# A graph aggregation laid out anew: loads land in the low parts' memory, x is normalised behind the group's first chunk, constants load last

## The chip, the cores and the metric

One Trainium2 chip, eight cores, one program on all of them at once. Each core computes its own 512 rows of the result from its own 512 rows of the adjacency matrix; the node features x and x2 and all the weights are the same for every core. The metric is the device time of the slowest core in microseconds, as the median of several executions. Before the change it is 91.55 us (three executions: 91.18, 91.55 and 91.73 us).

## The reference, cut to what matters

```python
def layernorm(x):  return (x - mean(x)) / sqrt(var(x) + 1e-5)      # over 128 features
def conv(x, a, eps, W, b):                                         # three layers
    ax = a @ x;  h = ax + (1 + eps) * ax                           # a: 4096 x 4096, x: 4096 x 128
    for i in range(3):  h = relu(h @ W[i].T + b[i])
    return h
x = x + concat(conv(layernorm(x), adj, ...W1), conv(x2, adj, ...W2)) @ Wm.T + bm
x = x + moe(layernorm(x))     # shared MLP + 4 experts, softmax gates, best two kept
```

All of it is float32. The two products `adj @ layernorm(x)` and `adj @ x2` are nearly all of the arithmetic.

## The kernel before, in words

**Splitting.** TensorE multiplies float32 operands fast only in the type `fp32r`, which keeps fewer bits. So each operand is split: the high part is the number rounded to fp32r, the low part is the number less its high part, and a product is the sum of three matmuls: `z_hi*adj_hi` (L808), `z_lo*adj_hi` (L811), `z_hi*adj_lo` (L814). "z" is the stationary side: node features, either layernorm(x) (branch 0, `agg[0]`) or x2 (branch 1, `agg[1]`). The adjacency matrix is the moving side, 512 columns wide (one column for each of the core's rows).

**Tiling.** The 4096 nodes are 32 tiles of 128 nodes. Two tiles of the adjacency matrix are a chunk (512 KB), so there are 16 chunks; four tiles of x and of x2 (256 KB each) are a group, so there are 8 groups of two chunks. The first `CUT` = 6 chunks are transferred and split as two pieces of 512 columns, the others whole. A chunk costs 12 matmuls: 2 tiles, 2 branches, 3 products. In the last two chunks every matmul is cut into two halves of 256 columns, so that the rest of the kernel can start with the first half of the rows.

**Who does what.** SyncE issues every DMA in program order. The raw data lands in rings: `adj_raw` has 8 slots, x and x2 have 3 slots each in `work`; a load into a used slot waits until its splits are done. ScalarE (ACT) makes `adj_hi` from `adj_raw` (L429), the x2 high part for groups 0 to 2 (L417), normalises x into `ztmp` with one activation per tile (L440, scale `rstd`, bias `shift`) and rounds it to `z_hi` (L451, two tiles at a time). VectorE (DVE) makes `adj_lo` (L542), the moments of x (L548, L554), the x2 high part from group 3 on (L567), and z's low part (L581); in group 0 it also normalises two tiles (L560). GpSimd (POOL) turns the moments into `rstd` and `shift` (L365, L388, L371, L394) and makes the x2 low part (L376) from group 1 on.

**Order.** Each engine's order is written out by hand, one group after the other. On TensorE a group is: branch 1 over both chunks, then branch 0 over both chunks. The moments of group g+1 are taken on DVE while group g is split. A hand-written table then sets the order of the rest on each engine (here called the tail: the convolution layers, the merge, the second layernorm, gates, experts, output; two halves of the rows interleaved). The tail's tables are the same in both kernels. TensorE does ten throw-away matmuls on zeros before its first real one (L819, `WARM_UP`).

**Constants.** `cst`, `bcol`, `bbc`, `brow` are loaded behind group 3, the weights, the second experts' weights and `own_x` at the end. ACT rounds the first-layer weights (L478), POOL takes their low part (L397) and adds a bias to `own_x` (L403).

## Time and profile before

| | |
|---|---|
| median of three executions | 91.55 us |
| the profiled execution's own time | 90.64 us |
| its span, slowest core (core 1) | 88.8 us |
| spans of the eight cores | 86.5 to 88.8 us |
| TensorE busy / weight loads busy | 87% / 66% of the span |
| DVE / ACT / POOL busy | 63% / 58% / 40% |
| DMA: bytes, mean over the span | 14.79 MB, 166 GB/s |
| transfers end | about 52 us after the start |

The span is the time from the first to the last instruction of one core. The profiled execution took 1.84 us more than its span, and 0.91 us less than the median execution. Busy shares average over two very different stages: an aggregation until about 59 us, in which DMA, ACT, DVE and POOL feed TensorE, and a tail without transfers. A busy TensorE in this profile is not TensorE at its peak, since the ends of its matmuls are modelled: the pace is read from the distance between the starts of successive matmuls.

### The profile page before, as it was taken

To read this page: it belongs to the slowest core of one execution; us is meant where nothing else is said; L and a number is where in the kernel's file an instruction comes from. 1 tells how busy PE (TensorE), PEld (TensorE's weight loads), DVE (VectorE), ACT (ScalarE), POOL (GpSimd) and SP (SyncE) were. 2 spreads that over 40 slices of the span, in tenths; PEclk is the share of its full clock that TensorE was granted. 3 is DMA by queue.
4 is the path that set the end of the run, shared out by engine and by line. 5 is a ranking of instruction groups with operands and counts; after the bars stand their busy time and mean duration, and the time that the engine had idled before them with its cause. 6 is when DMAs were issued, how large, how long until landed. Compare 5 with 4: busy or idle time off the path is not lost.

```text
span 88.8 us, 1264 instructions; the slowest of 8 cores (86.5 to 88.8 us)
## 1 busy us (share of the span) xinstructions
PE 77.5 (87%) x376; PEld 59.1 (66%) x376; DVE 56.1 (63%) x191; ACT 51.8 (58%) x107; POOL 35.9 (40%) x55
## 2 busy tenths in 40 slices
PE   4950999999999979899996997499999999999960
PEld 1300777888868668588665686398995598876750
DVE  1161979849996569997399990413367485746250
ACT  6024797699980789942999803941222509497300
POOL 5043009958469753589550695084001203000000
PEclk9999999999999999999999999965999999999999
DMA  1989999999879999999999300000000000000011
GB/s 30 260 137 291 294 341 325 348 322 319 217 202 333 296 361 286 355 319 328 345 368 302 132 11 0 0 7 0 0 0 0 0 0 0 4 0 7 0 59 59
DMA packets 6659, 14.79 MB, mean 166 GB/s; under 512 B 878, under 2 KB 1532, under 8 KB 6524
## 3 DMA queue, kind: packets, MB, share of 16 engines
q1 hardware_dynamic: 6652, 14.71, 54.0%
q8 instruction: 3, 0.05, 0.2%
q14 instruction: 4, 0.03, 0.1%
HBM read 14.44 MB, written 0.26 MB: 166 GB/s over the span
## 4 chain that ended last, share of the span: by engine, by line
PE 28%; DMA 22%; DVE 14%; POOL 14%; ACT 14%; issue 3%; SPq 2%; POOLq 0%; ACTq 0%
DMA adj_raw<-in_adj_dram 22%; POOL rstd L371 7%; ACT work L440 7%; PE banks L859 5%; DVE adj_lo L542 4%; PE banks L958 3%; POOL neg_mean L388 3%; ACT z_hi L451 3%; ACT adj_hi L429 3%; DVE z_lo L581 3%; PE banks L925 3%; DVE stats L548 2%; PE banks L873 2%; PE banks L808 2%; PE banks L888 2%
## 5 line engine op out<-in xcount | busy, mean ns | idle before, releaser
L808 PE MATMUL banks<-adj_hi,z_hi 128*128 128x512 f32 (+1 forms) x72 | 29.5, 409 | 6.8 <-ACT adj_hi L429 3.0
L814 PE MATMUL banks<-adj_lo,z_hi 128*128 128x512 f32 (+1 forms) x72 | 27.7, 385 | 0.0
L811 PE MATMUL banks<-adj_hi,z_lo 128*128 128x512 f32 (+1 forms) x72 | 27.7, 384 | 0.0
L808 PEld LDWEIGHTS banks<-adj_hi,z_hi 128*128 128x128 f32 x72 | 14.6, 203 | 13.3 <-DVE z_lo L581 5.5
L542 DVE TENSOR_TENSOR adj_lo<-adj_raw,adj_hi 128x512 fp32r<-128x512 f32 (+1 forms) x22 | 19.8, 933 | 3.6 <-ACT adj_hi L429 3.4
L429 ACT ACTIVATE adj_hi<-adj_raw 128x512 fp32r<-128x512 f32 (+1 forms) x22 | 17.5, 818 | 5.1 <-DMA adj_raw<-in_adj_dram 5.1
L440 ACT ACTIVATE work<-work,shift,rstd 128x128 f32<-128x128 f32 x30 | 13.1, 483 | 9.8 <-POOL shift L394 9.8
L482 ACT ACTIVATE work<-banks,bcol 128x256 f32<-128x256 f32 x22 | 9.7, 476 | 11.6 <-PE banks L859 7.9
L814 PEld LDWEIGHTS banks<-adj_lo,z_hi 128*128 128x128 f32 x72 | 14.4, 200 | 2.6 <-DVE adj_lo L542 0.2
L811 PEld LDWEIGHTS banks<-adj_hi,z_lo 128*128 128x128 f32 x72 | 14.5, 202 | 2.3
L376 POOL TENSOR_TENSOR z_lo<-work,z_hi 128x512 fp32r<-128x512 f32 x7 | 9.1, 1293 | 12.2 <-DVE z_hi L567 6.5
L371 POOL TENSOR_TENSOR rstd<-var,mhalf 128x4 f32<-128x4 f32 (+1 forms) x10 | 12.9, 1293 | 0.2
L581 DVE TENSOR_TENSOR z_lo<-work,z_hi 128x256 fp32r<-128x256 f32 x16 | 8.3, 522 | 7.3 <-ACT z_hi L451 7.3
L365 POOL TENSOR_TENSOR var<-mv,eps 128x4 f32<-128x4 f32 (+1 forms) x10 | 2.8, 281 | 20.8 <-DVE mv L554 20.8
L548 DVE BATCH_NORM_STATS2 stats<-work 128x6 f32<-128x128 f32 x36 | 7.9, 278 | 3.9 <-DMA work<-in_x_dram 3.8
L859 PE MATMUL banks<-work,w_plain 128*128 128x256 f32 x28 | 8.7, 426 | 0.2
L451 ACT ACTIVATE z_hi<-work 128x256 fp32r<-128x256 f32 x16 | 6.7, 418 | 0.5
L859 PEld LDWEIGHTS banks<-work,w_plain 128*128 128x128 f32 x28 | 5.1, 210 | 1.5 <-ACT work L482 0.7
L664 DVE TENSOR_SCALAR work<-banks,bcol 128x256 f32<-128x256 f32 x6 | 2.9, 478 | 4.8 <-PE banks L859 4.8
L819 PE MATMUL banks<-idle 128*128 128x512 bf16 x10 | 4.4, 631 | 1.2 <-DVE idle L609 1.2
L388 POOL TENSOR_TENSOR neg_mean<-zero,mv 128x4 f32<-128x4 f32 x8 | 5.2, 648 | 0.0
L958 PE MATMUL banks<-w_plain,work 128*128 128x128 f32 x24 | 3.7, 287 | 0.0
(86 smaller groups left out, 78.3 us busy)
## 6 DMA issues: line engine op xcount, KB each, us to landing
adj_raw<-in_adj_dram SPq DMA_DIRECT2D x10, 512.0 KB, 11.1
work<-in_x_dram SPq DMA_DIRECT2D x16, 256.0 KB, 9.1
adj_raw<-in_adj_dram SPq DMA_DIRECT2D x12, 256.0 KB, 8.6
w_plain<-in_weights_dram SPq DMA_DIRECT2D x1, 1152.0 KB, 11.3
x_bias<-in_own_x_dram SPq DMA_DIRECT2D x1, 256.0 KB, 13.3
out_dram<-y SPq DMA_DIRECT2D x2, 128.0 KB, 2.0
cst<-in_consts_dram SPq DMA_DIRECT2D x1, 201.0 KB
w_exp<-in_w_exp_dram SPq DMA_DIRECT2D x1, 128.0 KB, 13.4
```

The source lines that it names most:

```text
L371: nc.gpsimd.tensor_tensor(rstd[:, slot, ts], var[:, slot, ts], mhalf[:, ts], ALU.pow).then_inc(rstd_sem, 1)
L429: nc.scalar.activation(adj_hi[:, c % SPLIT_RING, cols], adj_raw[:, c % RAW_RING, cols], ACT.Copy).then_inc(adj_hi_ready, 1)
L440: last = nc.scalar.activation(ztmp[:, g % 2, tile_cols(t)], x_slot(g)[:, tile_cols(t)], ACT.Identity, scale=rstd[:, g % 2, t:t + 1], bias= ...
L451: nc.scalar.activation(z_hi[:, nodes, 0:P], by_tile(ztmp[:, g % 2, cols]), ACT.Copy).then_inc(z_hi_ready, 1)
L482: return nc.scalar.activation(dst, src, ACT.Relu, bias=bcol[:, bias_col:bias_col + 1])
L542: nc.vector.tensor_tensor(adj_lo[:, c % SPLIT_RING, cols], adj_raw[:, c % RAW_RING, cols], adj_hi[:, c % SPLIT_RING, cols].bitcast(F32), A ...
L548: last = nc.vector.bn_stats(stats[:, slot, t, :], src[:, tile_cols(t)])
L581: nc.vector.tensor_tensor(z_lo[:, nodes, 0:P], by_tile(ztmp[:, g % 2, cols]), z_hi[:, nodes, 0:P].bitcast(F32), ALU.subtract).then_inc(z_l ...
L808: nc.tensor.matmul(dst, zh, ah, start=start, stop=False)
L811: nc.tensor.matmul(dst, zl, ah, start=False, stop=False)
L814: return nc.tensor.matmul(dst, zh, al, start=False, stop=stop)
L859: return nc.tensor.matmul(dst, wtile(w_plain, k), rhs, start=start, stop=stop)
```

## The change

The arithmetic stays. What differs:

- **Memory.** There are no rings for raw data. Raw x, raw x2 and the raw adjacency matrix each have a place for every group and chunk, and this place is the memory of the low part: `z_raw` is `z_lo` under another type, `adj_raw` is `adj_lo`. The low part is written over the raw data, and x is normalised in place. No load waits for anything. The ring of `adj_hi` grows from 4 to 6 chunks. The branch becomes an outer dimension of z.
- **Loads.** x is loaded two groups ahead and x2 one, between the chunks. The constants go behind the last chunk, then the weights in two parts (the convolutions' and the merge's first, with a semaphore of their own), then `own_x`, then the second experts' weights.
- **ACT.** All of x2's high parts, all normalising (four tiles in one go behind the group's first chunk) and one rounding per group. It no longer rounds the first-layer weights.
- **DVE.** All low parts, x2's included; moments two groups ahead; no x2 high parts, no normalising in the aggregation. The setup of small constants follows the last low part.
- **POOL.** Only the moments' last steps during the aggregation; then it rounds the first-layer weights itself.
- **TensorE.** Groups 0 and 1 by branch as before; from group 2 on it takes both branches of one chunk, then the next chunk. 13 warm-up matmuls for 10, and 2 throw-away ones behind each tile of chunk 0 in branch 1 (`BRIDGE`). 4 chunks are cut in pieces, not 6.

```diff
-        z_hi = sb("z_hi", [P, NODES, 2 * P], F32R)
-        z_lo = sb("z_lo", [P, NODES, 2 * P], F32R)
-        adj_raw = sb("adj_raw", [P, RAW_RING, CCOLS])
-        adj_hi = sb("adj_hi", [P, SPLIT_RING, CCOLS], F32R)
-        adj_lo = sb("adj_lo", [P, SPLIT_RING, CCOLS], F32R)
+        def shared_home(name, raw_name, shape):
+            sb(f"{name}_home", shape)
+            offset = nc.sbuf_base - 4 * math.prod(shape[1:])
+            return (nc.alloc_sbuf_tensor_at(raw_name, shape, F32, offset=offset),
+                    nc.alloc_sbuf_tensor_at(name, shape, F32R, offset=offset))
+        z_hi = sb("z_hi", [P, 2, NODES, P], F32R)
+        z_raw, z_lo = shared_home("z_lo", "z_raw", [P, 2, NODES, P])
+        adj_hi = sb("adj_hi", [P, HI_RING, CCOLS], F32R)
+        adj_raw, adj_lo = shared_home("adj_lo", "adj_raw", [P, CHUNKS, CCOLS])
...
         @block.sync
+            load_x(0)
+            load_x2(0)
+            load_chunk(0)
+            load_chunk(1)
+            load_x(1)
+            load_x2(1)
+            load_chunk(2)
+            load_x(2)
+            load_chunk(3)
+            load_x2(2)
+            load_x(3)
+            for g in range(BY_BRANCH, XG):
+                load_chunk(CPG * g)
+                if g + 2 < XG:
+                    load_x(g + 2)
+                load_chunk(CPG * g + 1)
+                if g + 1 < XG:
+                    load_x2(g + 1)
+            (bbc, bcol, brow, cst, conv weights, other weights, own_x, w_exp2)
...
         @block.gpsimd
-                if g > 0:
-                    split_x2(g)
-                if g >= 2:
-                    pool.wait_ge(ln_done, ln_count(g - 2, 1))
...
+            pool.wait_ge(weights_landed, 32)
+            nc.gpsimd.tensor_copy(first_hi[:], w_plain[:, W_FIRST * P:W_COLS]).then_inc(first_hi_ready, 1)
...
         @block.scalar
+            def normalise_x(g):
+                act.wait_ge(shift_ready, g + 1)
+                for t in range(T):
+                    rows = z_raw[:, 0, T * g + t, :]
+                    last = nc.scalar.activation(rows, rows, ACT.Identity, scale=rstd[:, g, t:t + 1],
+                                                bias=shift[:, g, t:t + 1])
+                last.then_inc(ln_done, 1)
...
+            for g in range(BY_BRANCH, XG):
                 split_chunk(CPG * g)
+                normalise_x(g)
+                split_z(g)
+                if g + 1 < XG:
+                    split_x2(g + 1)
                 split_chunk(CPG * g + 1)
+            act.wait_ge(const_landed, 64)      # then sel
...
         @block.vector
+            for g in range(BY_BRANCH, XG):
                 split_chunk(CPG * g)
+                if g + 2 < XG:
+                    x_stats(g + 2)
+                    x_moments(g + 2)
+                split_z(g)
                 split_chunk(CPG * g + 1)
+                if g + 1 < XG:
                     split_x2(g + 1)
+            setup()
...
         @block.tensor
-                if c == 0 and k == 0 and v == 1:
-                    pe.wait_ge(*x2_lo_signal(0))
+                if v == 1 and k == 0 and c % CPG == 0:
+                    pe.wait_ge(x2_lo_ready, c // CPG + 1)
...
+            for g in range(BY_BRANCH):
+                for c in range(CPG * g, CPG * (g + 1)):
+                    for k in range(CW):
+                        aggregate(agg[1], c, 1, k, everything, start=(c == 0 and k == 0), stop=False)
+                        if c == 0:
+                            keep_warm(BRIDGE)
+                pe.wait_ge(z_lo_ready, g + 1)
+                for c in range(CPG * g, CPG * (g + 1)):
+                    for k in range(CW):
+                        ins = aggregate(agg[0], c, 0, k, everything, start=(c == 0 and k == 0), stop=False)
+                    ins.then_inc(adj_used, 1)
+            for c in range(CPG * BY_BRANCH, CHUNKS - LAST):
+                pe.wait_ge(adj_lo_ready, ready(c))
                 for v in (1, 0):
+                    if v == 0:
+                        pe.wait_ge(z_lo_ready, c // CPG + 1)
+                    for k in range(CW):
+                        ins = aggregate(agg[v], c, v, k, everything, start=False, stop=False)
+                ins.then_inc(adj_used, 1)
...
-            pe.wait_ge(weights_landed, 32)
+            pe.wait_ge(conv_weights_landed, 16)
```

**ACT at the start of the program.** Before: (L417 is x2's high part, L429 a piece of the adjacency matrix, L451 a rounding of normalised x, L440 normalising)

```order
L417 ACTIVATE z_hi<-work 128x4x128
L429 ACTIVATE adj_hi<-adj_raw 128x512 x4
L451 ACTIVATE z_hi<-work 128x2x128
L440 ACTIVATE work<-work,shift,rstd 128x128 x2
L451 ACTIVATE z_hi<-work 128x2x128
L417 ACTIVATE z_hi<-work 128x4x128
L429 ACTIVATE adj_hi<-adj_raw 128x512 x4
```

and with the change (L375, L380, L402 and L395 do these four things):

```order
L375 ACTIVATE z_hi<-z_raw 128x512
L380 ACTIVATE adj_hi<-adj_raw 128x512
L395 ACTIVATE z_raw<-z_raw,shift,rstd 128x128 x4
L380 ACTIVATE adj_hi<-adj_raw 128x512
L402 ACTIVATE z_hi<-z_raw 128x512
L380 ACTIVATE adj_hi<-adj_raw 128x512 x2
L375 ACTIVATE z_hi<-z_raw 128x512
L380 ACTIVATE adj_hi<-adj_raw 128x512 x4
```

Group 0's four tiles are now all normalised by ACT, between the first and the second piece of chunk 0; before, all four pieces of the first two chunks came first.

**DVE from its first low part on.** Before: (L614 and L581 are low parts of x2 and x, L542 of the adjacency matrix, L560 normalising, L548 to L554 the moments)

```order
L614 TENSOR_TENSOR z_lo<-work,z_hi 128x4x128
L542 TENSOR_TENSOR adj_lo<-adj_raw,adj_hi 128x512 x2
L560 TENSOR_SCALAR work<-work,mv,rstd 128x128 x2
L542 TENSOR_TENSOR adj_lo<-adj_raw,adj_hi 128x512 x2
L581 TENSOR_TENSOR z_lo<-work,z_hi 128x2x128 x2
L548 BN_STATS stats<-work 128x6 x4
L552 COPY waiter<-stats 128x1
L554 BN_AGGR mv<-stats 128x2 x4
```

and with the change (L535 and L540 are x2's and x's low part, L494 and L500 the adjacency matrix's, L525 to L511 the moments):

```order
L535 TENSOR_TENSOR z_lo<-z_raw,z_hi 128x512
L494 TENSOR_TENSOR adj_lo<-adj_raw,adj_hi 128x512 x3
L525 BN_STATS stats<-z_raw 128x6 x4
L509 COPY waiter<-stats 128x1
L511 BN_AGGR mv<-stats 128x2 x4
L494 TENSOR_TENSOR adj_lo<-adj_raw,adj_hi 128x512
L540 TENSOR_TENSOR z_lo<-z_raw,z_hi 128x512
L535 TENSOR_TENSOR z_lo<-z_raw,z_hi 128x512
```

The moments of group 1 now stand ahead of the fourth low part, which is chunk 1's second piece, and x2's low part of group 1 has come over from POOL.

**DVE in a later group.** Before, a whole group (the low part of x in two halves around the next group's moments, and x2's high part L567):

```order
L542 TENSOR_TENSOR adj_lo<-adj_raw,adj_hi 128x1024 x2
L567 CAST z_hi<-work 128x4x128
L548 BN_STATS stats<-work 128x6 x4
L581 TENSOR_TENSOR z_lo<-work,z_hi 128x2x128
L552 COPY waiter<-stats 128x1
L554 BN_AGGR mv<-stats 128x2 x4
L581 TENSOR_TENSOR z_lo<-work,z_hi 128x2x128
```

and with the change, group 2 and the start of group 3:

```order
L500 TENSOR_TENSOR adj_lo<-adj_raw,adj_hi 128x1024
L525 BN_STATS stats<-z_raw 128x6 x4
L509 COPY waiter<-stats 128x1
L511 BN_AGGR mv<-stats 128x2 x4
L540 TENSOR_TENSOR z_lo<-z_raw,z_hi 128x512
L500 TENSOR_TENSOR adj_lo<-adj_raw,adj_hi 128x1024
L535 TENSOR_TENSOR z_lo<-z_raw,z_hi 128x512
L500 TENSOR_TENSOR adj_lo<-adj_raw,adj_hi 128x1024
```

The moments taken here belong to the group after the next one; before they were the next group's.

## Rows read from the trace of the kernel before

**Rows 1.** The page's first line.
```profile
span 88.8 us, 1264 instructions; the slowest of 8 cores (86.5 to 88.8 us)
```
**Rows 2.** Windows of core 1, then core 5: stretch and length, busy us, PEclk, DMA.
```profile
14.00:56.00 42.00, 38.95 (x169) 30.09 (x167) 33.11 (x101) 30.28 (x59) 27.38 (x35) 1.00 0.84 269
56.00:62.00 6.00, 5.26 (x25) 4.70 (x26) 2.12 (x5) 2.88 (x7) 3.05 (x2) 0.72 0.01 3
...
56.00:62.00 6.00, 5.68 (x39) 5.27 (x40) 2.59 (x7) 3.27 (x7) 3.07 (x2) 1.00 0.01 3
```
**Rows 3.** Waits of TensorE: total us, times, longest.
```profile
PE banks L808 <- DVE z_lo L581: 2.9, 5, 1.5
PE banks L808 <- DVE adj_lo L542: 0.8, 1, 0.8
```
**Rows 4.** Timeline of TensorE: start, duration, line, [idle before].
```profile
8.71 0.77 PE L808 MATMUL banks<-adj_hi,z_hi 128*128 128x512 f32 x1 [3.03 <-ACT adj_hi L429]
...
13.96 0.41 PE L808 MATMUL banks<-adj_hi,z_hi 128*128 128x512 f32 x1
...
22.22 0.39 PE L808 MATMUL banks<-adj_hi,z_hi 128*128 128x512 f32 x1
...
24.71 0.39 PE L814 MATMUL banks<-adj_lo,z_hi 128*128 128x512 f32 x1
...
53.52 0.28 PE L811 MATMUL banks<-adj_hi,z_lo 128*128 128x256 f32 x1
...
54.72 0.28 PE L814 MATMUL banks<-adj_lo,z_hi 128*128 128x256 f32 x1
56.49 0.39 PE L808 MATMUL banks<-adj_hi,z_hi 128*128 128x256 f32 x1 [1.49 <-DVE z_lo L581]
...
58.64 0.41 PE L808 MATMUL banks<-adj_hi,z_hi 128*128 128x256 f32 x1
```
**Rows 5.** The chain of waits, in order of time, behind the aggregation.
```profile
60.13 1.71 PE banks L859 x4
...
62.58 0.86 PE banks L859 x4
```
**Rows 6.** Timeline of ACT.
```profile
7.93 1.31 ACT L429 ACTIVATE adj_hi<-adj_raw 128x512 fp32r<-128x512 f32 x2 [2.97 <-DMA adj_raw<-in_adj_dram]
...
14.87 0.63 ACT L429 ACTIVATE adj_hi<-adj_raw 128x512 fp32r<-128x512 f32 x1 [0.62 <-DMA adj_raw<-in_adj_dram]
...
19.95 2.18 ACT L429 ACTIVATE adj_hi<-adj_raw 128x512 fp32r<-128x512 f32 x4
22.04 0.86 ACT L440 ACTIVATE work<-work,shift,rstd 128x128 f32<-128x128 f32 x2
...
44.52 1.99 ACT L429 ACTIVATE adj_hi<-adj_raw 128x1024 fp32r<-128x1024 f32 x2
```
**Rows 7.** Timeline of DVE.
```profile
12.97 0.86 DVE L548 BATCH_NORM_STATS2 stats<-work 128x6 f32<-128x128 f32 x4
...
14.23 2.01 DVE L542 TENSOR_TENSOR adj_lo<-adj_raw,adj_hi 128x512 fp32r<-128x512 f32 x3
...
20.60 2.50 DVE L542 TENSOR_TENSOR adj_lo<-adj_raw,adj_hi 128x512 fp32r<-128x512 f32 x4
...
38.16 2.35 DVE L542 TENSOR_TENSOR adj_lo<-adj_raw,adj_hi 128x1024 fp32r<-128x1024 f32 x2
```
**Rows 8.** Timeline of POOL: the moments' last steps, groups 0 and 5; a subtraction.
```profile
5.57 0.48 POOL L365 TENSOR_TENSOR var<-mv,eps 128x4 f32<-128x4 f32 x1 [3.92 <-DVE mv L554]
...
7.31 0.20 POOL L394 TENSOR_TENSOR shift<-neg_mean,rstd 128x4 f32<-128x4 f32 x1
...
38.07 0.23 POOL L365 TENSOR_TENSOR var<-mv,eps 128x4 f32<-128x4 f32 x1 [0.77 <-DVE mv L554]
...
41.52 0.20 POOL L394 TENSOR_TENSOR shift<-neg_mean,rstd 128x4 f32<-128x4 f32 x1
...
58.02 1.83 POOL L397 TENSOR_TENSOR first_lo<-w_plain,first_hi 128x768 fp32r<-128x768 f32 x1 [3.40 <-ACT first_hi L478]
```
**Rows 9.** The page's DMA rate in 40 slices of 2.22 us.
```profile
GB/s 30 260 137 291 294 341 325 348 322 319 217 202 333 296 361 286 355 319 328 345 368 302 132 11 0 0 7 0 0 0 0 0 0 0 4 0 7 0 59 59
```

More of the change, by code:

```diff
@@ L1 @@
+import math
 from contextlib import ExitStack
@@ L22 @@
 CW = 2
-RAW_RING = 8
-SPLIT_RING = 4
-PIECE_RING = 3
+HI_RING = 6
 LAST = 2
-ACT_X2 = 3
-CUT = 6
-WARM_UP = 10
+CUT = 4
+BY_BRANCH = 2
+WARM_UP = 13
+BRIDGE = 2
 LN_EPS = 1e-5
@@ L141, in gnn_moe_kernel @@
         work = sb("work", [P, 9, ROWS])
-        ztmp = work[:, 7:9, :]
         x1, ln_x1 = work[:, 7, :], work[:, 8, :]
@@ L167, in gnn_moe_kernel @@
         zero = sb("zero", [P, T])
-        neg_mean = sb("neg_mean", [P, 2, T])
-        shift = sb("shift", [P, 2, T])
+        neg_mean = sb("neg_mean", [P, XG, T])
+        shift = sb("shift", [P, XG, T])
         waiter = sb("waiter", [P, 1])
@@ L317, in load_chunk @@
                 if c < CUT:
-                    for k, landed in enumerate((cut_landed[c], adj_landed[c])):
-                        sp.dma_start(adj_raw[:, c, k * ROWS:(k + 1) * ROWS],
-                                     adj[:, c * CCOLS + k * ROWS:c * CCOLS + (k + 1) * ROWS]).then_inc(landed, 16)
-                    return
-                if c >= RAW_RING:
-                    sp.wait_ge(adj_hi_ready, ready(c - RAW_RING))
-                    sp.wait_ge(adj_lo_ready, ready(c - RAW_RING))
@@ L432, in normalise_x @@
-            def normalise_x(g, part):
-                if part == 0 or g == 0:
-                    act.wait_ge(shift_ready, g + 1)
-                if g >= 2:
-                    act.wait_ge(z_lo_ready, z_count(g - 2, part))
-                for t in part_tiles(part):
-                    last = nc.scalar.activation(ztmp[:, g % 2, tile_cols(t)], x_slot(g)[:, tile_cols(t)], ACT.Identity,
-                                                scale=rstd[:, g % 2, t:t + 1], bias=shift[:, g % 2, t:t + 1])
-                last.then_inc(ln_done, 1)
@@ L444, in split_z @@
-            def split_z(g, part):
-                if g == 0 and part == 0:
-                    act.wait_ge(ln_dve, 1)
-                else:
-                    act.wait_ge(ln_done, ln_count(g, part))
-                nodes, cols = z_tiles(g, part)
-                nc.scalar.activation(z_hi[:, nodes, 0:P], by_tile(ztmp[:, g % 2, cols]), ACT.Copy
-                                     ).then_inc(z_hi_ready, 1)
+                act.wait_ge(x2_landed[g], 16)
+                nc.scalar.activation(x_rows_of(z_hi, 1, g), x_rows_of(z_raw, 1, g), ACT.Copy).then_inc(x2_hi_ready, 1)
@@ L814, in aggregate, with keep_warm @@
                 return nc.tensor.matmul(dst, zh, al, start=False, stop=stop)
+            def keep_warm(n):
+                for _ in range(n):
+                    nc.tensor.matmul(banks[:, 7, :], idle[:, 0:P], idle[:], start=True, stop=True)
             pe.wait_ge(idle_ready, 1)
-            for _ in range(WARM_UP):
-                nc.tensor.matmul(banks[:, 7, :], idle[:, 0:P], idle[:], start=True, stop=True)
-            pe.wait_ge(*x2_hi_signal(0))
+            keep_warm(WARM_UP)
+            pe.wait_ge(x2_hi_ready, 1)
@@ L821, in _ @@
             everything = slice(0, ROWS)
-            for g in range(XG):
-                chunks = [c for c in range(CPG * g, CPG * (g + 1)) if c < CHUNKS - LAST]
-                for v in (1, 0):
-                    for c in chunks:
-                        if v == 0:
-                            pe.wait_ge(z_lo_ready, z_count(g, c - CPG * g))
-                        elif c >= CUT:
-                            pe.wait_ge(adj_lo_ready, ready(c))
-                        if v == 1 and c == CPG * g and g > 0:
-                            pe.wait_ge(*x2_lo_signal(g))
-                        for k in range(CW):
-                            ins = aggregate(agg[v], c, v, k, everything, start=(c == 0 and k == 0), stop=False)
-                        if v == 0:
-                            ins.then_inc(adj_used, 1)
+            for g in range(BY_BRANCH):
[9 more added lines that the diff above has]
+                    ins.then_inc(adj_used, 1)
```

254 lines of the change are left out of this document (108 added, 146 removed).

## The prediction

> **What bounds the kernel now.** I read the spans first, then the windows, TensorE's waits, its timeline, and the timelines of the engines that feed it. The span is 88.8 us [rows 1]. From 14 to 56 us TensorE is busy for 38.95 of 42 us at a granted clock of 1.00, while DMA moves 269 GB/s on average [rows 2], though it shows 319 to 348 GB/s wherever nothing holds it back [rows 9]. What TensorE waits for there is mostly the low part of x, 2.9 us in five waits, and once `adj_lo` [rows 3]. So the aggregation is a TensorE stream with holes, and the holes come from the engines that prepare its operands.
>
> The timeline gives the stream's size. Between the starts at 22.22 and 24.71 us lie 11 matmuls of 512 columns: 0.226 us each; between 53.52 and 54.72 lie 10 of 256 columns: 0.12 us each [rows 4]. Branch 0 of group 0 starts at 13.96 us. By then 12 of the full matmuls are done (14 chunks x 12 = 168 in all); 156 are left, x 0.226 = 35.3 us, and 24 halved ones, x 0.12 = 2.9 us. Without holes the aggregation of the first half would end at 13.96 + 38.2 = 52.2 us. It ends at 58.64 us, where the second half's first matmul starts [rows 4]. **Holes: 6.4 us**, with the restart of the pipeline behind each. The 12 matmuls before 13.96 took 5.25 us, 0.44 us each [rows 4]: that is the pace at 1.2 GHz, half of the other.
>
> Behind the longest hole (54.72 to 56.49 us) core 1's clock falls: 0.72 on average in 56 to 62 us, where core 5, with the same program, has 1.00 [rows 2]. In the chain four convolution matmuls take 1.71 us at 60.13 and the next four 0.86 us at 62.58 [rows 5]. The stretch from 58.64 to 61.84 (60.13 + 1.71) is six aggregation matmuls and those four; at full clock it would be 6 x 0.12 + 0.86 = 1.6 us. **The low clock costs 1.6 us** on such a core.
>
> **The change, part by part.**
>
> *Loads.* The same bytes, with no wait in SyncE's queue. The first nine transfers bring the same amounts in the same order but for x before x2 in group 1. To place later ones I count pieces of 256 KB: chunk 3's first piece was the 11th, and ACT waited for it until 14.87 us [rows 6]; now it is the 12th, as x of group 2 stands ahead of it. At 325 GB/s (between 319 and 348 [rows 9]) a piece is 0.8 us. That puts chunk 3 complete (13th) at 16.5, chunk 4 (17th) at 19.7, chunk 5 at 22.1, chunk 6 at 24.6, the last chunk (48th) at 44.7, the constants near 47, the convolution weights near 49, the rest near 52 us. A group is 1.5 MB, 4.85 us, against 24 x 0.226 = 5.4 us on TensorE: transfers stay ahead, with growing slack.
>
> *ACT.* One piece costs 0.53 us (four from 19.95 to 22.04), a whole chunk 1.0, two normalisings 0.86 [rows 6]; rounding four tiles of z or x2 is as large as a piece. A group is 1.0 + 1.7 + 0.55 + 0.55 + 1.0 = 4.8 us, under 5.4. At the start: first piece done 8.5 (as before [rows 6]), four normalisings until 10.2, second piece 10.75, z 11.3, chunk 1 at 11.8 and 12.35, x2 13.0, chunk 2 13.6 and 14.6, chunk 3 16.2 and 17.0.
>
> *DVE.* A piece's low part is 0.62 us, a whole chunk's 1.17; moments 1.26 us from the first to the next work (12.97 to 14.23) [rows 7]. A group is 2 x 1.17 + 1.26 + 2 x 0.62 = 4.85 us, again under 5.4. At the start: first piece 9.25, then it waits for ACT, second 11.4, third 12.5, moments of group 1 until 13.7, fourth 14.35, x of group 0 15.0, x2 15.6, chunk 2 16.3 and 16.9, moments 18.1, chunk 3 18.7 and 19.35, moments 20.55, x of group 1 21.2, x2 21.8, chunk 4 23.0.
>
> *TensorE, first groups.* Branch 0 of group 0 can start at 15.05 instead of 13.96: **1.1 us later**, since ACT now normalises before the second piece and DVE takes moments before the fourth. The four bridging matmuls, and three more at the start, lie in time in which operands are missing and cost nothing as long as those waits stand; without them they would cost 4 x 0.23 to 4 x 0.44 us. Branch 0 ends 17.8, branch 1 of group 1 20.5, and branch 0 waits for x of group 1: start 21.25, **a hole of 0.7 us**.
>
> *TensorE, from there.* 132 full matmuls and the 24 halved ones: 29.8 + 2.9 = 32.7 us, so 53.95 us without further holes. For holes, the closest race is group 2: chunk 4's low part is there at 23.0, needed at 24.0.
>
> *POOL.* The last steps of the moments took 1.94 us in group 0 (5.57 to 7.51) and 3.65 us in group 5 (38.07 to 41.72), where DVE subtracted at the same time [rows 8]; in the kernel before, the long form lies inside the holes, since ACT waits for it. Now the moments are two groups ahead. Only in groups 1 and 2 is it near: at 3.65 us group 2's is ready at 21.9, where ACT would want it at 21.3 and chunk 5's low part then comes 0.3 us late. I add **0.4 us**: the end is 54.35 us, against 58.64: **4.3 us gained**. If POOL's steps run at the short length this term is 0.
>
> *Setup and tail.* The constants' setup on DVE and `sel` on ACT follow the last low part near 49.5 us and are done by 51.5, under TensorE's stream until 54. The first-layer weights on POOL: a copy I bound by 0 and by the subtraction of the same size, 1.83 us [rows 8], and take as 1.8; with that subtraction and the bias it is over near 57, and its first user on the path is the merge, behind six dependent layers of the first half's convolutions: nothing. With no long hole ahead of it, the clock should not fall behind the aggregation, which gives back **1.6 us** on core 1. The rest of the tail, 88.8 - 61.84 = 26.96 us, is unchanged.
>
> *A rule that speaks against a denser stream.* The rows show eight cores with TensorE over 90% busy for 42 us at 1.00 [rows 2]. The Trainium skill (TensorE: Matmul & The Clock Gate, section Seeing it yourself) says that a die goes to 13/16 of the clock soon after a third core on it starts dense matmuls; by it the 32.7 us would be some 7.5 us longer, an estimate from that page. The trace disagrees so far.
>
> **Sum.** Span: 54.35 + 1.6 + 26.96 = 82.9 us. With the 1.84 us around it 84.7 us, against the profiled execution's 90.64. The median stands 0.91 us above that execution, so I predict **85.6 us**.
>
> **Rivals.**
>
> *The clock in the first groups.* From 8.6 to 15 us TensorE gets 16 matmuls, and waits near 10, 13 and 14.5 us. It was such a sparse stretch, 54.7 to 57.7 us, that preceded the low clock in rows 2. If the clock is low at 15 us, 8 to 12 matmuls cost 0.44 instead of 0.226 us: 1.7 to 2.6 us, which nothing gives back: 87.3 to 88.2 us. Against it: five of these microseconds are full if the matmuls start slow, as they did before. Chance 0.22.
>
> *A feeder becomes the bound.* ACT's and DVE's groups are 0.55 us shorter than TensorE's, but they pass work to each other six times a group. If each hand-over costs 0.2 us, a group takes 6.0 us, and six groups give 3.6 us more holes: 89.2 us. Against it: back-to-back splits in the rows show such gaps only with a wait. Chance 0.08.
>
> *The transfer queue, slower than before.* TensorE's tail, even its remaining aggregation matmuls, now waits for constants and convolution weights at the end of the queue. Up to there it is 13.4 MB, and some 1.3 had come by 8 us. The forecast breaks even with before if these land at 60.5 us, that is at (13.4 - 1.3 + 0.7) / 52.5 = 244 GB/s, 0.7 being what was in flight when a piece landed. Two slices of before are at 202 and 217 [rows 9], with the constants' small packets and held loads. If all eight cores' unheld queues ran at 230, the weights would land at 63.7 us: 94.8 us. For it only those slices; all the others between 6.7 and 48.8 us, at 286 or more, speak against. Chance 0.04.
>
> *A lower clock under the denser stream.* A full matmul at the lower level costs 0.21 us more, so 28 of them eat the gain; 45 (a quarter of the stream) would give 95 us. The Trainium skill's rule above names such a limit. Chance 0.03.
>
> *Nothing gained*, because the holes come from hand-overs that stay, or reappear before the tail: 91.5 us. Chance 0.03.
>
> The forecast itself has 0.60, with its own range 84.0 to 87.0: below by the 0.4 and 0.7 us that need not come, and about half a microsecond of scatter; above by 1.4 us of further small holes. The range for 8 in 10 reaches through the clock rival: **84.0 to 88.5 us**. A measurement of this kernel tells about 1% (0.9 us) from no change. Faster by over 1%: 0.60 + 0.22 + 0.08 less a little for worse versions of the last = 0.89. Within 1%: 0.05. Slower: 0.06.
>
> **What would show it.** The waits of TensorE for z_lo after 22 us should be near nothing; starts of successive matmuls 0.226 us apart through all group boundaries; branch 0 of group 0 starting near 15 us and group 1's near 21.3; the second half's first matmul near 54 us; DMA at 320 GB/s or more without the dip at 22 to 27 us, the last chunk landing by 45; a clock of 1.00 in the six microseconds behind the aggregation on all cores. The prediction is wrong if ACT waits for `shift` beyond group 2, if the clock is low after 15 us, or if TensorE's first tail wait is for the weights.

## The result, and the profile after

| | before | changed |
|---|---|---|
| median | 91.37 us (90.88 to 91.73, 4 executions) | 85.05 us (84.08 to 85.65, 4 executions) |
| ratio, 95% interval | | 0.923 (0.914 to 0.932) |
| profiled execution | 90.64 us | 84.08 us |
| spans of the eight cores | 86.5 to 88.8 us | 81.5 to 82.3 us |

The forecast was 85.6 us. Here and below the ratios compare undisturbed executions and the medians take in all of them; the run with moments one group ahead has only disturbed ones, and the profile of a disturbed execution is read for what its single cores wait for, not for its total. The page of the changed kernel begins (its first line, then busy shares, TensorE's clock and the DMA's share and rate in 40 slices of 2.06 us):

```profile
span 82.3 us, 1220 instructions; the slowest of 8 cores (81.5 to 82.3 us)
...
PE 75.6 (92%) x383; PEld 57.6 (70%) x383; DVE 55.6 (68%) x181; ACT 51.8 (63%) x103; POOL 28.4 (34%) x49
...
PEclk9999957999999999999999999999999999999998
DMA  1998999999999999899989971000000000000011
GB/s 23 254 184 253 308 249 369 325 324 337 263 355 315 351 300 338 286 369 310 301 300 284 302 274 64 12 0 0 0 0 0 0 0 0 0 8 0 4 64 64
```

TensorE went from 87% to 92% busy, and the two slices at 202 and 217 GB/s [rows 9] are gone: between 15 and 48 us none is under 263. On the whole the transfers came no faster, though: in 15 to 48 us they moved 314 GB/s before (core 1) and 316 now (core 6). The same windows as in [rows 2], for core 6 (busy us of TensorE, its weight loads, DVE, ACT and POOL; granted clock; DMA share; GB/s), with the first microseconds ahead of them:

```profile
8.00:14.00 6.00, 5.26 (x15) 3.02 (x16) 4.02 (x14) 4.90 (x11) 0.64 (x2) 0.72 1.01 308
14.00:56.00 42.00, 41.66 (x200) 34.44 (x199) 35.43 (x95) 33.68 (x61) 22.93 (x30) 1.00 0.83 268
56.00:62.00 6.00, 5.87 (x37) 5.04 (x36) 3.57 (x12) 1.43 (x3) 0.00 (x0) 1.00 0.00 0
```

In 42 us TensorE now does 200 matmuls where it did 169, at the same clock; and behind the aggregation the clock is 1.00, where core 1 had 0.72. Of the five waits for x's low part, 2.9 us in sum [rows 3], one of 0.3 us is left on core 6 (engine, line waited for; total us, times, longest):

```profile
PE banks L768 <- ACT adj_hi L380: 1.9, 2, 1.5
...
PE banks L768 <- DVE z_lo L540: 0.3, 1, 0.3
```

The two waits for `adj_hi` lie before 13 us. The timeline of TensorE (start, duration, line; the distance of starts is the pace) at the steps that the prediction placed:

```profile
14.51 0.50 PE L768 MATMUL banks<-adj_hi,z_hi 128*128 128x512 f32 x1
...
19.87 0.39 PE L774 MATMUL banks<-adj_lo,z_hi 128*128 128x512 f32 x1
20.59 0.50 PE L768 MATMUL banks<-adj_hi,z_hi 128*128 128x512 f32 x1 [0.34 <-DVE z_lo L540]
...
50.78 0.28 PE L768 MATMUL banks<-adj_hi,z_hi 128*128 128x256 f32 x1
...
53.65 0.28 PE L768 MATMUL banks<-adj_hi,z_hi 128*128 128x256 f32 x1
```

Branch 0 of group 0 starts at 14.51 us, branch 0 of group 1 at 20.59 behind the only hole (0.72 us between starts, where 0.23 is the pace), the halved matmuls at 50.78, the second half's first at 53.65. From 20.59 to 53.65 are 33.06 us for the 32.7 us of work that the prediction counted. So 58.64 - 53.65 = 5.0 us come from the aggregation, and the rest (58.64 to 88.8, 30.2 us before; 53.65 to 82.3, 28.65 us now) is 1.5 us shorter.

### The profile page after: what moved, and what is told of

It is laid out like the page before. It is cut to its first block, busy times and chain, and to the rows that moved or that the text cites. A ratio compares the mean times of both kernels' runs of the same rounds, so it can differ in the third digit from the quotient of the medians.

```text
span 82.3 us, 1220 instructions; the slowest of 8 cores (81.5 to 82.3 us)
## 1 busy us (share of the span) xinstructions
PE 75.6 (92%) x383; PEld 57.6 (70%) x383; DVE 55.6 (68%) x181; ACT 51.8 (63%) x103; POOL 28.4 (34%) x49
## 4 chain that ended last, share of the span: by engine, by line
PE 68%; DVE 14%; DMA 7%; ACT 5%; POOL 1%; SPq 1%; issue 1%
PE banks L768 15%; PE banks L774 15%; PE banks L771 14%; DMA adj_raw<-in_adj_dram 7%; PE banks L825 5%; DVE adj_lo L494 4%; PE banks L924 4%; DVE stats L525 3%; PE banks L891 3%; PE banks L839 2%; ACT adj_hi L380 2%; PE banks L854 2%; ACT z_raw L395 2%; DVE z_lo L540 1%; PE banks L856 1%; PE banks L855 1%
## 5 line engine op out<-in xcount | busy, mean ns | idle before, releaser
L500 DVE TENSOR_TENSOR adj_lo<-adj_raw,adj_hi 128x1024 fp32r<-128x1024 f32 x12 | 14.6, 1219 | 2.3 <-ACT adj_hi L388 2.2
L334 POOL TENSOR_TENSOR var<-mv,eps 128x4 f32<-128x4 f32 (+1 forms) x10 | 4.9, 495 | 28.9 <-DVE mv L511 28.8
L395 ACT ACTIVATE z_raw<-z_raw,shift,rstd 128x128 f32<-128x128 f32 x32 | 13.1, 480 | 0.0
L388 ACT ACTIVATE adj_hi<-adj_raw 128x1024 fp32r<-128x1024 f32 x12 | 12.1, 1047 | 0.6 <-DMA adj_raw<-in_adj_dram 0.6
L525 DVE BATCH_NORM_STATS2 stats<-z_raw 128x6 f32<-128x128 f32 x32 | 6.9, 275 | 2.3 <-DMA z_raw<-in_x_dram 2.3
L779 PE MATMUL banks<-idle 128*128 128x512 bf16 x17 | 7.3, 595 | 1.2 <-DVE idle L567 1.2
L494 DVE TENSOR_TENSOR adj_lo<-adj_raw,adj_hi 128x512 fp32r<-128x512 f32 x8 | 5.3, 680 | 4.4 <-ACT adj_hi L380 4.4
L380 ACT ACTIVATE adj_hi<-adj_raw 128x512 fp32r<-128x512 f32 x8 | 4.9, 625 | 4.7 <-DMA adj_raw<-in_adj_dram 4.6
L375 ACT ACTIVATE z_hi<-z_raw 128x512 fp32r<-128x512 f32 x8 | 5.0, 622 | 2.5 <-DMA z_raw<-in_x_dram 2.5
L540 DVE TENSOR_TENSOR z_lo<-z_raw,z_hi 128x512 fp32r<-128x512 f32 x8 | 5.4, 669 | 0.3 <-ACT z_hi L402 0.2
L535 DVE TENSOR_TENSOR z_lo<-z_raw,z_hi 128x512 fp32r<-128x512 f32 x8 | 5.5, 683 | 0.0
```

The costliest lines, as they stand in the source:

```text
L388: nc.scalar.activation(adj_hi[:, c % HI_RING, :], adj_raw[:, c, :], ACT.Copy).then_inc(adj_hi_ready, 1)
L395: last = nc.scalar.activation(rows, rows, ACT.Identity, scale=rstd[:, g, t:t + 1], bias=shift[:, g, t:t + 1])
L494: nc.vector.tensor_tensor(adj_lo[:, c, cols], adj_raw[:, c, cols], adj_hi[:, c % HI_RING, cols].bitcast(F32), ALU.subtract).then_inc(adj_l ...
L500: nc.vector.tensor_tensor(adj_lo[:, c, :], adj_raw[:, c, :], adj_hi[:, c % HI_RING, :].bitcast(F32), ALU.subtract).then_inc(adj_lo_ready, 1)
L525: last = nc.vector.bn_stats(stats[:, g, t, :], z_raw[:, 0, T * g + t, :])
L779: nc.tensor.matmul(banks[:, 7, :], idle[:, 0:P], idle[:], start=True, stop=True)
```

## The experiments

Twelve runs in three groups, each beside its own executions of the kernel before (medians 91.41, 91.06 and 91.11 us). The changed kernel again, first, as the yardstick.

**The changed kernel again.**

> The changed kernel once more, as the yardstick for the runs beside it. Both theories: 0.92 to 0.93 of the kernel before, span 81.5 to 82.5 us, the second half's first aggregation matmul near 53.7 us.

84.34 us (84.08 to 85.14), ratio 0.937 (0.929 to 0.946). Spans 81.9 to 82.6 us. Between this ratio and the 0.923 of the first measurement lies the same kernel, so differences of 1.5% between groups tell nothing.

### Are the free loads what pays?

**Old load waits put back.** Every place stays, but a load waits as if the rings were there:

```diff
 # load_x
+                if g >= 3:
+                    sp.wait_ge(ln_done, g - 2)
 # load_x2
+                if g >= 3:
+                    sp.wait_ge(x2_lo_ready, g - 2)
 # load_chunk
+                    if c >= 8:
+                        sp.wait_ge(adj_lo_ready, ready(c - 8))
```

> The changed kernel with the old waits of the loads put back (x waits until x three groups back is normalised, x2 until its low part three groups back is made, a chunk until the low part eight chunks back is made). Theory A (the holes closed because the moments come early and ACT normalises behind the first chunk; the held loads were not what made them): the x of group 5 would be issued near 22.7 us and land near 25, DVE wants it near 27.8, so 0 to 1 us slower than the changed kernel. Rival B (the gain is that the loads run free): the holes before z_lo and adj_lo come back, 2 to 4 us slower.

89.61 us (88.51 to 90.72), ratio 0.988 (0.979 to 0.996) where the yardstick has 0.937: four fifths of the gain, about five microseconds, are gone, more than either forecast had. SyncE's issues on core 4, and what TensorE shows:

```profile
9.56 0.45 SPq L293 DMA_DIRECT2D adj_raw<-in_adj_dram  x1
18.32 0.33 SPq L274 DMA_DIRECT2D z_raw<-in_x_dram  x1
18.69 0.43 SPq L293 DMA_DIRECT2D adj_raw<-in_adj_dram  x1
```
```profile
25.14 0.39 PE L780 MATMUL banks<-adj_lo,z_hi 128*128 128x512 f32 x1
28.58 0.50 PE L774 MATMUL banks<-adj_hi,z_hi 128*128 128x512 f32 x1 [3.05 <-DVE adj_lo L506]
...
30.24 0.63 PE L774 MATMUL banks<-adj_hi,z_hi 128*128 128x512 f32 x1
30.67 0.63 PE L777 MATMUL banks<-adj_hi,z_lo 128*128 128x512 f32 x1
```

Between 9.56 and 18.32 us SyncE issues nothing: it stands at x of group 4, which now waits for group 1 to be normalised, and chunk 5, which has a place and nothing to wait for, is behind it. TensorE then misses chunk 5 for 3.4 us, and behind the hole its matmuls start 0.43 us apart, the pace of the low clock.

**The same with one place more for x.**

```diff
-                if g >= 3:
-                    sp.wait_ge(ln_done, g - 2)
+                if g >= 4:
+                    sp.wait_ge(ln_done, g - 3)
```

> The changed kernel with the old waits of the loads put back, but x waits for the group four back instead of three (x2 three back, chunks eight back, as in the run with rings). If that run lost its time only because a ring of three places cannot hold x two groups ahead, so that SyncE stood at x of group 4 with chunk 5 and x2 of group 3 queued behind it: x of group 4 then waits for the normalising of group 0 (done near 10 us), nothing is held, and the time is that of the changed kernel, 0 to 0.5 us slower. If held loads cost as such: 3 us or more slower again.

84.22 us (83.99 to 89.35), ratio 0.930 (0.924 to 0.937): the yardstick. Most of the waits are still there, 12.4 us in the queue of core 4 where the run before had 18.4:

```profile
SPq L274 <- ACT z_raw L401: 10.3, 3, 6.0
SPq L293 <- DVE adj_lo L506: 1.7, 3, 1.4
```

Twelve microseconds of waits at the head of the queue cost nothing; the one of 8.3 us that stood ahead of chunk 5 cost about five, with the low clock behind the hole. With x loaded two groups ahead, a ring of three is one too few.

**Free loads alone**, in the kernel before: a place for each group of x and x2 in place of three.

```diff
-PIECE_RING = 3
+PIECE_RING = 8
+        raw_x = sb("raw_x", [P, 10, ROWS])
-            return work[:, g % PIECE_RING, :]
+            return raw_x[:, g, :]
-            return work[:, PIECE_RING + g % PIECE_RING, :]
+            return work[:, g, :] if g < 6 else raw_x[:, 2 + g, :]
```

> The kernel before with a place for every group of x and x2, so that no load of x or x2 waits (chunks keep their ring of eight). Theory A (the chain moments, POOL, ACT, low part sets the holes): the moments come up to 1 us earlier in some groups, five holes before z_lo stay, 0 to 1.5 us faster than before. Rival B (free loads are the gain): 3 us or more faster.

90.92 us, ratio 0.9985 (0.990 to 1.008): nothing, to within 1%. (The chunks keep their ring of eight here.) The holes stay, since they were made behind the transfers.

### Early moments

**Moments one group ahead, in the changed kernel**, at the same place in DVE's order.

```diff
-            x_stats(3)
-            x_moments(3)
...
-                if g + 2 < XG:
-                    x_stats(g + 2)
-                    x_moments(g + 2)
+                if g + 1 < XG:
+                    x_stats(g + 1)
+                    x_moments(g + 1)
```

> The changed kernel with the moments of x taken one group ahead, at the same place in DVE's order. Moments of group 3 are then done at 23.6 us, POOL's steps take 2.0 to 3.7 us more, and ACT wants them at 25.75: up to 1.5 us of waiting on ACT in a group, of which the slack before TensorE's branch 0 takes most. Theory A in the form 'the place behind the first chunk is enough': 0 to 1 us slower. Theory A in the form 'two groups ahead is what closes the holes': 3 us slower or more, with ACT waiting for shift in every group.

88.33 us (86.48 to 89.04), ratio 0.981 (0.972 to 0.991), 4 us over the yardstick. That is the "3 us slower or more" of one forecast, but not by its reason: ACT's waits for `shift` are small (core 4):

```profile
ACT z_raw L395 <- POOL shift L351: 1.6, 5, 0.4
```

The time goes elsewhere. TensorE, DVE and POOL of the same core at the end of the first half:

```profile
53.47 0.28 PE L772 MATMUL banks<-adj_lo,z_hi 128*128 128x256 f32 x1
55.84 0.36 PE L766 MATMUL banks<-adj_hi,z_hi 128*128 128x256 f32 x1 [2.09 <-DVE gate_bias L563]
```
```profile
51.19 0.16 DVE L546 TENSOR_SCALAR scale<-bbc 128x2 f32<-128x2 f32 x1
51.26 0.21 DVE L548 CAST brow_hi<-brow 14x128 fp32r<-14x128 f32 x1
51.50 0.85 DVE L550 TENSOR_TENSOR brow_lo<-brow,brow_hi 14x128 f32<-14x128 f32 x1
52.38 1.82 DVE L553 TENSOR_SCALAR brow_lo<-brow_lo,cst 14x128 f32<-14x128 f32 x1
54.23 1.25 DVE L557 SCALAR_TENSOR_TENSOR brow_ext<-brow_hi,cst,brow_lo 14x128 fp32r<-14x128 f32 x1
...
55.48 0.21 DVE L563 TENSOR_SCALAR gate_bias<-cst,bcol 128x4 f32<-128x4 f32 x1
```
```profile
51.38 0.82 POOL L353 CAST first_hi<-w_plain 128x768 fp32r<-128x768 f32 x1 [4.67 <-DMA w_exp<-in_w_exp_dram]
52.29 1.83 POOL L355 TENSOR_TENSOR first_lo<-w_plain,first_hi 128x768 fp32r<-128x768 f32 x1
54.08 1.26 POOL L361 TENSOR_TENSOR x_bias<-x_bias,bbc 128x512 f32<-128x512 f32 x1
```

DVE's setup began at 51.19 us, 0.2 us before POOL's work on the weights, and took 4.5 us instead of 1.5: three operations on 14 rows last as long as POOL's copy, subtraction and addition do, and end just behind them. TensorE waits for the last one. Seven of the eight cores of this execution show it, with waits of 1.0 to 2.1 us.

The two longest cores (86.4 and 86.0 us; core 4 has 84.3) lose more than this wait. On core 1 it is 2.0 us, and behind it the clock falls (the window in the form of [rows 2]):

```profile
58.00:60.00 2.00, 2.00 (x9) 1.89 (x8) 0.63 (x2) 0.47 (x1) 0.00 (x0) 0.50 0.00 0
```

On core 0 POOL began while DVE was still at the last low part of the adjacency matrix, which took 1.81 us where it takes 1.23 on core 4; `scale`, a 128x2 operation of 0.16 us, then took 1.81 us, and the second half's first matmul started at 57.50 us.

**The same, with POOL held until the setup is done.**

```diff
+            pool.wait_ge(dve_setup, 4)
             nc.gpsimd.tensor_copy(first_hi[:], w_plain[:, W_FIRST * P:W_COLS]).then_inc(first_hi_ready, 1)
```

> The run with moments one group ahead, and POOL waits for DVE's small constants before it rounds the first-layer weights. Theory (the two engines collide: DVE's seven small operations took 4.4 instead of 1.5 us while POOL rounded the weights, and TensorE's tail waited for them): the small operations take 1.5 us again, TensorE's wait of 1.0 to 2.3 us before its tail goes, span 82.5 to 83.5 us, at most 1.5 us over the changed kernel. Rival (the wait is there because everything on DVE comes late): the wait stays at 1 us or more and the span above 84 us.

84.41 us (83.92 to 86.64), ratio 0.930 (0.923 to 0.936): the yardstick. On core 4 DVE's 14-row operations are short and TensorE has no wait for them; POOL follows:

```profile
51.14 0.28 DVE L551 TENSOR_TENSOR brow_lo<-brow,brow_hi 14x128 f32<-14x128 f32 x1
51.45 0.27 DVE L554 TENSOR_SCALAR brow_lo<-brow_lo,cst 14x128 f32<-14x128 f32 x1
51.76 0.34 DVE L558 SCALAR_TENSOR_TENSOR brow_ext<-brow_hi,cst,brow_lo 14x128 fp32r<-14x128 f32 x1
```
```profile
52.45 0.83 POOL L354 CAST first_hi<-w_plain 128x768 fp32r<-128x768 f32 x1 [6.10 <-DVE gate_bias L564]
```

The second half's first matmul starts at 53.1 to 54.1 us on all eight cores, as in the changed kernel. So nearly all of the 4 us were the collision and what it brought with it, and the second group of lead is worth nothing that shows, in this order of DVE's work. The changed kernel itself was not run with POOL held, so what its own two groups of lead spare it there is not separated.

**Early moments in the kernel before**, on top of the free loads: DVE takes group g+1's moments ahead of group g's chunks, and POOL finishes them before it makes x2's low part.

```diff
 # DVE
+                if 0 < g < XG - 1:
+                    x_stats(g + 1)
+                    x_moments(g + 1)
                 split_chunk(CPG * g)
...
-                if g + 1 < XG:
-                    x_stats(g + 1)
...
-                if g + 1 < XG:
-                    x_moments(g + 1)
...
 # POOL, behind the moments' last steps instead of ahead of them
-                if g > 0:
-                    split_x2(g)
...
+                if g > 0:
+                    split_x2(g)
```

> The same, with the moments of the next group taken ahead of this group's chunks on DVE, and POOL doing them ahead of x2's low part. Theory A: shift is there when ACT wants it, the holes before z_lo close (some 4 us), and with the last one the low clock behind the aggregation (1.6 us): 4 to 6 us faster than before. Rival B: no better than the kernel with free loads alone, within 1 us of it.

89.58 us, ratio 0.984 (0.976 to 0.992). The expected 4 to 6 us did not come; it is 1.3 us below the run with free loads, a little outside the rival's 1 us too. Core 5's DVE, and TensorE:

```profile
30.40 0.87 DVE L549 BATCH_NORM_STATS2 stats<-raw_x 128x6 f32<-128x128 f32 x4 [3.96 <-DMA raw_x<-in_x_dram]
```
```profile
28.88 0.39 PE L814 MATMUL banks<-adj_lo,z_hi 128*128 128x512 f32 x1
32.91 0.50 PE L808 MATMUL banks<-adj_hi,z_hi 128*128 128x512 f32 x1 [3.64 <-DVE adj_lo L543]
```

Now the moments ask for x before it has come, and the chunk behind them in DVE's order waits too. The place of x in the queue has to move with them. **So, x one group earlier as well:**

```diff
-                    load_x(g)
+                    if g == 1:
+                        load_x(g)
+                    if g + 1 < XG:
+                        load_x(g + 1)
```

> The kernel before with places for all x and x2, the moments ahead of the chunks on DVE and ahead of x2's low part on POOL, and now x loaded one group earlier as well. In the run without the earlier load DVE stood 4.0 us at x of group 4, with that group's chunks queued behind it, and then TensorE ran low for two and a half microseconds. Theory A (moments, their load and the queues behind them are the holes): that hole goes too, 85.5 to 87 us, within 1 to 2.5 us of the changed kernel. Rival (the order of ACT and TensorE and the shared memory carry half of the gain): 88 us or more.

88.28 us (87.75 to 88.85), ratio 0.969 (0.964 to 0.975): 2.8 us faster than before, 4 us short of the changed kernel. The forecast of 85.5 to 87 us fell, the rival's 88 or more held, by little. No core has a low clock in 56 to 62 us. One of the two longest, core 3 (87.0 us), has these holes left, and no wait for x's low part:

```profile
17.68 0.50 PE L811 MATMUL banks<-adj_hi,z_hi 128*128 128x512 f32 x1 [1.08 <-POOL z_lo L380]
...
35.96 0.50 PE L811 MATMUL banks<-adj_hi,z_hi 128*128 128x512 f32 x1 [1.10 <-DVE adj_lo L546]
...
50.03 0.50 PE L811 MATMUL banks<-adj_hi,z_hi 128*128 128x512 f32 x1 [1.51 <-DVE adj_lo L546]
```

### The order of normalising and chunks

**Both chunks of a group ahead of its x**, in the changed kernel, from group 2 on.

```diff
 # ACT
                 split_chunk(CPG * g)
+                split_chunk(CPG * g + 1)
                 normalise_x(g)
                 split_z(g)
                 if g + 1 < XG:
                     split_x2(g + 1)
-                split_chunk(CPG * g + 1)
 # DVE
-                split_z(g)
                 split_chunk(CPG * g + 1)
+                split_z(g)
```

> The changed kernel with ACT and DVE doing both chunks of a group before x (group 2 on), as before; moments stay two groups ahead. x's low part comes 1 to 1.2 us later in each group. If its place behind the first chunk is part of the gain: TensorE waits for z_lo in groups 2 and 3, 1 to 2 us slower. If the early moments alone closed the holes: 0 to 0.4 us.

86.53 us (85.62 to 87.62), ratio 0.956 (0.944 to 0.969): some 2 us over the yardstick of the same group, whose executions end at 85.14, and as the first forecast had it. The waits for `z_lo` are back on all eight cores, 1.0 to 2.4 us in sum. Core 3 has the longest, with the low clock's pace behind it:

```profile
24.53 0.39 PE L774 MATMUL banks<-adj_lo,z_hi 128*128 128x512 f32 x1
26.96 0.50 PE L768 MATMUL banks<-adj_hi,z_hi 128*128 128x512 f32 x1 [2.04 <-DVE z_lo L540]
...
28.25 0.63 PE L771 MATMUL banks<-adj_hi,z_lo 128*128 128x512 f32 x1
28.68 0.63 PE L774 MATMUL banks<-adj_lo,z_hi 128*128 128x512 f32 x1
```

### The start, and the clock

**No bridges, ten warm-up matmuls.**

```diff
-WARM_UP = 13
-BRIDGE = 2
+WARM_UP = 10
+BRIDGE = 0
```

> The changed kernel with 10 warm-up matmuls and none behind the tiles of chunk 0. Theory (operands set the pace until branch 0 of group 1, whatever the clock): branch 0 of group 1 starts at 20.4 to 20.9 us as before, 0 to 0.4 us slower. Rival (the bridges keep the clock up where it counts): a low clock behind 15 us, 1.5 to 2.6 us slower.

84.49 us (83.71 to 85.59), ratio 0.926 (0.921 to 0.932): the yardstick. Core 0 in 8 to 15 us:

```profile
8.00:15.00 7.00, 6.14 (x13) 3.81 (x14) 4.85 (x15) 5.73 (x12) 1.47 (x3) 0.53 1.00 304
```

The clock is near its low level for these 7 us, on most cores, and yet branch 0 of group 1 starts at 20.02 to 20.85 us, as in the changed kernel (19.87 to 20.90 in its two profiles). That start is set by DVE, whose chain of low parts and moments has no gap from 11.50 us on (core 0); TensorE, slow or not, gets there and waits.

**Branch 0 of group 0 started earlier**: both pieces of chunk 0 ahead of normalising on ACT, group 1's moments behind the low parts of group 0 on DVE.

```diff
 # ACT
             split_piece(0, 0)
-            normalise_x(0)
             split_piece(0, 1)
+            normalise_x(0)
 # DVE
             split_piece(1, 0)
-            x_stats(1)
-            x_moments(1)
             split_piece(1, 1)
             split_z(0)
+            x_stats(1)
+            x_moments(1)
```

> The changed kernel with ACT splitting both pieces of chunk 0 before it normalises group 0, and DVE making the low part of chunk 1's second piece and of x before it takes the moments of group 1. Theory (the new order at the start costs about a microsecond, and DVE works without a break from its third piece to the low part of x of group 1): DVE starts its second piece 1.1 us earlier, branch 0 of groups 0 and 1 start 0.7 to 1.2 us earlier, and so does everything behind: 0.7 to 1.2 us faster than the changed kernel. Rival (it waits for something else there, as chunk 2 or 3 landing): 0 to 0.3 us.

85.08 us (84.88 to 86.36), ratio 0.936 (0.931 to 0.940): not faster, and the spans, 82.4 to 83.3 us against 81.5 to 82.6 in the two profiles of the changed kernel, rather 0.7 us longer. ACT and TensorE of core 6:

```profile
18.43 1.65 ACT L395 ACTIVATE z_raw<-z_raw,shift,rstd 128x128 f32<-128x128 f32 x4 [1.67 <-POOL shift L351]
```
```profile
21.52 0.50 PE L768 MATMUL banks<-adj_hi,z_hi 128*128 128x512 f32 x1 [1.26 <-DVE z_lo L540]
```

Branch 0 of group 0 starts 0.4 us earlier than with the change, as a mean of eight cores, where 0.7 to 1.2 were expected. But group 1's moments come later, ACT waits for them, and branch 0 of group 1 starts 0.9 us later on core 6 and 0.8 as a mean. Neither forecast on record had this.

**The hole filled, in the kernel before**: eight throw-away matmuls behind 54.72 us in [rows 4], into a bank that nobody reads.

```diff
+                if v == 0:
+                    for _ in range(8):
+                        nc.tensor.matmul(banks[:, 7, :], idle[:, 0:P], idle[:], start=True, stop=True)
```

> The kernel before with 8 throw-away matmuls (1.7 us at 0.213 each) on TensorE in its longest hole, ahead of branch 0 of the last two chunks. Theory (the low clock behind the aggregation comes from that hole): the granted clock in 56 to 62 us is 1.00 on all cores, 1.0 to 1.6 us faster. Rival (the clock falls for another reason, or the filling pushes the real matmuls back by as much): 0.72 on most cores as before, 0 to 0.5 us slower.

90.21 us (89.74 to 90.99), ratio 0.996 (0.991 to 1.001): within the uncertainty, 0.4 us by the ratio. Core 1, TensorE and the window of [rows 2]:

```profile
55.19 0.28 PE L814 MATMUL banks<-adj_lo,z_hi 128*128 128x256 f32 x1
...
56.98 0.39 PE L808 MATMUL banks<-adj_hi,z_hi 128*128 128x256 f32 x1
```
```profile
56.00:62.00 6.00, 5.76 (x38) 4.75 (x37) 2.17 (x6) 3.67 (x9) 3.07 (x2) 1.00 0.01 3
```

The next real matmul starts at 56.98 us, 1.8 us later, so the hole is as long as before (1.77 us), but 38 matmuls run in the window where 25 did, and the clock is 1.00 on all eight cores. From the second half's first matmul to the end core 1 takes 87.4 - 59.02 = 28.4 us, against 88.8 - 58.64 = 30.2. In the kernel before, core 5 kept its clock at 1.00 [rows 2], and its second half starts at

```profile
58.11 0.28 PE L808 MATMUL banks<-adj_hi,z_hi 128*128 128x256 f32 x1
```

and takes 86.5 - 58.11 = 28.4 us as well. So the clock is worth 1.8 us on core 1, near what the prediction said; the slowest core of the program gains less, as not every core had lost it.

That the hole is what lets the clock fall is supported, not proved. The hole is there on all eight cores of the kernel before, and five had 0.72 behind it; with free loads alone it is there on all eight too, and two had a low clock. With the hole filled no core had one, and none in the two profiles of the changed kernel, which has no such hole.

## Why the prediction was right, and where its steps missed

The time, 85.05 against 85.6 us, came out by the mechanism named: **holes** in TensorE's stream close. By the steps, on core 6 of the changed kernel against core 1 of the kernel before:

- *Stream from group 1 on*: 32.7 us counted, 33.06 measured, with one restart of 0.1 us at 26.18 as the only other gap. Right.
- *Start*: branch 0 of group 0 at 15.05 us predicted, 14.51 measured; group 1's at 21.25 predicted, 20.59 measured; the hole is 0.72 us between starts, as said. Both were early by about 0.6 us, 0.4 of it from the very start (first matmul at 8.34 us, where [rows 4] had 8.71). That this order starts branch 0 of group 0 later costs nothing in the end: starting it earlier brought no gain, since group 1 gave it back.
- *POOL's 0.4 us in group 2*: not needed. The steps took 3.0 us (17.61 to 20.60), not 3.65. There is no hole there; one core's ACT waits 0.2 us for `shift` in group 2, and none in a later group.
- *End of the first half*: 54.35 predicted, 53.65 measured; the gain of 4.3 us was 5.0.
- *The clock behind the aggregation, 1.6 us*: the six microseconds are at 1.00. Filling the hole alone brought 1.8 us in that stretch of core 1, but only 0.4 us of the time, at an interval that reaches to no change. As a term of one core's sum it was right; that the hole is the cause is supported, and as a gain of the median it would be too large alone.
- *Tail*: 26.96 + 1.6 = 28.56 predicted, 28.65 measured.
- *POOL's copy*: taken as 1.8 us between 0 and 1.83; it is 0.83 us. Off the path, so without effect on the sum.
- *Setup under TensorE's stream, "nothing"*: **the step that missed**, though it cost nothing in the profiled core. It was put down as done by 51.5 us and free, with no look at what POOL does just then. In the changed kernel itself the last operation ends between 50.96 and 52.90 us on the eight cores, 1.9 us apart, and on core 2, where the setup began at 50.77 and POOL at 51.92, it took 2.1 us; in the second profile of it core 0's `gate_bias` ended at 53.45 and TensorE waited 0.3 us. With the moments one group ahead it cost 4 us, and in the run without bridges core 7 waited 1.6 us and had the longest span, 83.8 us against 81.7 to 82.4. The work that hides the setup lasts until 53.65 us, and what is left depends on which engine comes first.
- *Transfers*: the last chunk had landed by 45.5 us (issued at 28.6 us, and no chunk took longer than 16.8 us), as said. The sign "320 GB/s or more" was missed by little: 316 in 15 to 48 us; in 22 to 27 us it is 328 where it was 221.

The rivals. *Clock low in the first groups*: the clock was low before 15 us (0.72 on core 6 in 8 to 14 us, 0.53 without bridges), so its condition held half; it cost nothing, since DVE's chain is the later one, and from 15 us all cores have 1.00. The rival's price assumed that nothing would wait behind it. *A feeder as the bound*: no, but close in group 1. *The transfer queue*: no; the weights and the second experts' are there at 51.2 us, when POOL starts, and the constants before 48.2, when ACT makes `sel`. *A lower clock under the denser stream*: TensorE is busy for 41.4 to 42.0 of 42 us on the eight cores, at 1.00 (0.99 on one); the Trainium skill (TensorE: Matmul & The Clock Gate, section Seeing it yourself) expects 13/16 there, and the trace disagrees. *Nothing gained*: no.

**Which part carries the gain.** No single one. Free loads of x and x2 alone are worth nothing; early moments with the loads that they need 2.8 us; x behind the first chunk rather than both some 2 us, measured from the other end. The rest is argued only: with early moments the kernel before still has holes in group 1, near 36 us and before a late chunk, where the changed kernel has another order on ACT and DVE, takes each chunk in both branches, and does the setup last. How it splits over these three was not measured.

And each part punishes a half-made version: early loads with a ring one too short lose about five microseconds, early moments without early x lose a 4 us hole.

## What to carry to other kernels

A wait at the head of an in-order queue is paid by what stands behind it, so look at the transfer after the one that waits, and give a ring two places more than the groups that its loads run ahead (two ahead lost with three places and not with four). Where two engines prepare operands, take a stage's moments and scales early enough for the slowest hand-over, and move their loads with them. Before counting small DVE work as hidden, lay POOL's long operations beside it in time, and where they meet, make POOL wait.

## What the runs showed of the hardware

**Small DVE operations beside long ones of POOL.** A 14x128 operation that takes 0.27 to 0.34 us took 0.85, 1.82 and 1.25 us beside POOL's copy (0.82), subtraction (1.83) and addition (1.26), and ended just behind them: 52.38 + 1.82 = 54.20 us against 52.29 + 1.83 = 54.12. Even a 128x4 one, 0.21 us, took 1.81 us on core 0 of the changed kernel's second profile. The Trainium skill (SBUF — State Buffer, section 🔬 SBUF: two separate sides) says that GpSimd shares one pair of ports with those DVE operations that run in a two-port mode or have two inputs in SBUF, the on-chip memory, under a lock that is held for a whole instruction. The trace agrees: the operations end just behind POOL's, those with two tensor inputs (L550, L557) and one with a single one (L553).

**The clock after a hole.** The three holes of 2.4 to 4.0 us shown in mid-stream (up to 26.96, 28.58 and 32.91 us) were each followed by three to six matmuls near the full pace and then seven at 0.43 us, some 1.5 us more. Not every hole did this: in the same execution as the one up to 28.58, core 6 had one of 3.0 us and kept 1.00. In the 1.8 us hole of the kernel before, with throw-away matmuls in it, all eight cores kept the clock, and the real matmuls waited no longer.

**A copy on POOL**, 128x768 from float32 to fp32r, takes 0.83 us, less than half of the subtraction of that size (1.83).
